# Input transfers of 16 tiles in place of 8 in the first three row groups of a two-sided matmul kernel

## The chip, the cores and the metric

The kernel runs on one core of a Trainium2 chip. The metric is the device time of one execution in microseconds (us), the median of several executions.

## The reference

Two sparse 0/1 matrices of 1024 rows and 5128 features are multiplied by one weight matrix, mixed by side, and sent through three small layers:

```python
def _L0_rec_ref(us, them, w_in, b_in, W_ft, b_ft, W1, b1, W2, b2, Wo, bo):
    w = w_in @ W_ft + b_ft          # (1024, 5128) @ (5128, 128)
    b = b_in @ W_ft + b_ft
    l0 = us * jnp.concatenate([w, b], axis=1) + them * jnp.concatenate([b, w], axis=1)
    l0 = jnp.clip(l0, 0.0, 1.0)
    l1 = jnp.clip(l0 @ W1 + b1, 0.0, 1.0)     # 256 -> 32
    l2 = jnp.clip(l1 @ W2 + b2, 0.0, 1.0)     # 32 -> 32
    return l2 @ Wo + bo                        # 32 -> 1
```

All arrays are float32, so the two inputs together hold 42 MB; with the weights some 44.8 MB are read.

## The kernel before

The host lays the inputs out features first. A tile is 128 features (one per partition) by 512 columns: 256 rows of each of the two inputs. A group is 256 rows and 40 such tiles; there are four groups. The last 8 features of the 5128 and the bias go through a short matmul (L292) ahead of everything. The first three groups are called `x_main`, the last `x_last`; the last one is stored as two halves of 128 rows, so that it has 80 half tiles of 256 columns.

**The ring.** `x_ring` (L110) holds exactly one group, 40 tiles of 2 KB per partition, 80 KB in all. A tile of the next group goes where the tile of the same number of the group before was. SyncE issues every input transfer from one queue. For group 0 it issues six without a wait (L192 to L197, cuts `FIRST_CUTS`), with the weights in two transfers between them. For groups 1 and 2 (L198 to L202) each transfer first waits in `tiles_free` (L184 to L190) until the tiles that it overwrites have been converted by VectorE and checked by ScalarE. Group 1 goes by `WHOLE_PARTS` (five transfers, four of 8 tiles and one of 32 to 40), group 2 by `PARTS` (six). The last group goes in 16 pieces that shrink toward the end (`CUTS`, L50; L203 to L206).

**ScalarE** (L259) reads the low 16 bits of each value and adds them up, one instruction for each part of the cuts, as a check that the inputs have nothing there. It waits for the part's transfer (L262, L269, L274).

**VectorE** (`convert`, L383 to L387) turns two tiles (a unit, 1024 columns) at a time into the matmul's format, into one of five buffers `x_unit`; it waits for the transfer that the unit is in (L436, L443, L458), and until TensorE has used the unit five before. In group 0 it also splits the weights of every four tiles into a high and a low part (`split_weights`, L377 to L381), between the units. Written into its order are the mix of the group before after unit 3 (L445 to L448; it waits until TensorE has finished that group), and the clips and the copy of the small layers after units 7, 11 and 15. In the last group the mix of group 2 comes after the second and the fourth unit (`MIX_AFTER`).

**TensorE** (`multiply`, L280 to L287) does two matmuls of each tile, with the high and the low weights (L284, L285), so four of 512 columns for a unit, in order; it waits for each unit's conversion. The small layers of the group before (L295, L305, L309, L312) are put behind units 5, 9 and 13. After the last half tile come the mix, the layers and the check's total for the last 128 rows, then the store.

At the end (L213 on) stands a branch for inputs that do have low bits; it is not entered here.

The numbers that set the cuts:

```python
FIRST_CUTS = (0, 4, 8, 16, 24, 32, 40)
PART_CUTS = (0, 8, 16, 24, 32, 36, 40)
WHOLE_PARTS = PARTS[:-2] + [(PART_CUTS[-3], PART_CUTS[-1])]
CUTS = (0, 8, 16, 24, 32, 40, 48, 56, 62, 67, 70, 73, 75, 77, 78, 79, 80)
```

Of the kernel before, what the change touches and what calls it, by code (L numbers as in the profile page):

```python
# [30 lines left out]
FULL = GROUPS - 1  # L31
# [6 lines left out]
UT = 2  # L38
# [42 lines left out]

FIRST_CUTS = (0, 4, 8, 16, 24, 32, 40)
FIRST = list(zip(FIRST_CUTS, FIRST_CUTS[1:]))

PART_CUTS = (0, 8, 16, 24, 32, 36, 40)
PARTS = list(zip(PART_CUTS, PART_CUTS[1:]))


WHOLE_PARTS = PARTS[:-2] + [(PART_CUTS[-3], PART_CUTS[-1])]
CHECKS = len(FIRST) + (FULL - 1) * len(PARTS) + len(PIECES)  # L90


# [9 lines left out]
def build(nc, x_main, x_last, x_rem, w_main, small, row, out):  # L102
    with ExitStack() as ctx:
        def sb(name, shape, dt=F32):
            return ctx.enter_context(nc.sbuf_tensor(name, shape, dt))

        def sem(name):
            return ctx.enter_context(nc.semaphore(name))
# [21 lines left out]
        mixed = sb("mixed", [P, GC])  # L130
# [15 lines left out]
        def half_bank(h):  # L146
            return ft[:, FULL + h, 0:HC]

        x_landed = [sem(f"x_landed{c}") for c in range(len(PARTS))]
        first_landed = [sem(f"first_landed{k}") for k in range(len(FIRST))]  # L150
        piece_landed = [sem(f"piece_landed{k}") for k in range(len(PIECES))]
        w_landed = [sem(f"w_landed{k}") for k in range(len(W_FIRST))]
        checked = sem("checked")
# [28 lines left out]
        @block.sync  # L182
        def _(sp):
            def tiles_free(r, end):  # L184

                sp.wait_ge(converted, UNITS * (r - 1) + -(-end // UT))
                if r == 1:
                    sp.wait_ge(checked, sum(a < end for a, _ in FIRST))
                else:
                    sp.wait_ge(checked, len(FIRST) + len(PARTS) * (r - 2) + sum(a < end for a, _ in PARTS))  # L190

            for k, (a, b) in enumerate(FIRST):  # L192
                if k < len(W_FIRST):
                    c, d = W_FIRST[k]
                    sp.dma_start(w_sb[:, c:d], w_main[:, c:d]).then_inc(w_landed[k], 16)  # L195
                sp.dma_start(x_ring[:, GC * a:GC * b],  # L196
                             x_main[0, :, a:b].rearrange("p t n -> p (t n)")).then_inc(first_landed[k], 16)  # L197
            for r in range(1, FULL):  # L198
                for c, (a, b) in enumerate(PARTS if r == FULL - 1 else WHOLE_PARTS):
                    tiles_free(r, b)  # L200
                    sp.dma_start(x_ring[:, GC * a:GC * b],
                                 x_main[r, :, a:b].rearrange("p t n -> p (t n)")).then_inc(x_landed[c], 16)  # L202
            for k, (a, b) in enumerate(PIECES):  # L203
                tiles_free(FULL, -(-b // 2))
                sp.dma_start(x_ring[:, HC * a:HC * b],
                             x_last[:, HC * a:HC * b]).then_inc(piece_landed[k], 16)  # L206

            sp.wait_ge(y_ready, GROUPS)
            sp.dma_start(out, y_sb[:, :]).then_inc(out_stored, 16)
            sp.wait_ge(redo_known, 1)  # L210
            general = sp.value_load(redo[:, :], min_val=0, max_val=1)
            sp.wait_ge(out_stored, 16)
            with sp.If(general != 0):  # L213
                halves = x_last.rearrange("p (h t n) -> p h t n", h=2, n=HC)
                for c in range(SLOTS):
                    for a in (0, T // 2):
                        sp.dma_start(x_full[:, c, a:a + T // 2],
                                     x_main[0, :, T * c + a:T * c + a + T // 2]).then_inc(again_landed[c], 16)
                with sp.Fori(1, FULL) as g:
                    for c in range(SLOTS):  # L220
                        sp.wait_ge(again_used[c], g)
                        for a in (0, T // 2):
                            sp.dma_start(x_full[:, c, a:a + T // 2],
                                         x_main[g, :, T * c + a:T * c + a + T // 2]).then_inc(again_landed[c], 16)
                for c in range(SLOTS):
                    sp.wait_ge(again_used[c], FULL)
                    for h in range(2):
                        sp.dma_start(x_full[:, c, :, HC * h:HC * h + HC],
                                     halves[:, h, T * c:T * c + T]).then_inc(again_landed[c], 16)
                sp.wait_ge(y_ready, 2 * GROUPS)  # L230
                sp.dma_start(out, y_sb[:, :]).then_inc(out_stored, 16)
                sp.wait_ge(out_stored, 32)
# [16 lines left out]
        @block.scalar  # L249
        def _(act):  # L250
            act.dma_start(small_sb[:, :], small).then_inc(small_landed, 16)
            act.wait_ge(ones_set, 1)
            act.dma_start(xr_sb[0:P:APART, :], x_rem).then_inc(rem_landed, 16)
            act.dma_start(row_sb[:, :].rearrange("o (k n) -> o k n", k=SPREAD), row[:, :, 0:ROW]).then_inc(row_landed, 16)

            def sum_low(buf, a, b, place):

                low = x_ring[:, a:b].bitcast(U16)[:, 0::2]
                nc.scalar.activation(low_copy[:, buf, 0:b - a], low, ACT.Copy, accum_out=place).then_inc(checked, 1)  # L259

            for k, (a, b) in enumerate(FIRST):
                act.wait_ge(first_landed[k], 16)  # L262
                if k >= 2:
                    act.wait_ge(checked, k - 1)
                sum_low(k % 2, GC * a, GC * b, low_sums[:, k:k + 1])
            with act.Fori(1, FULL) as r:
                for c, (a, b) in enumerate(PARTS):
                    i = len(PARTS) * (r - 1) + len(FIRST) + c
                    act.wait_ge(x_landed[c], 16 * r)  # L269
                    act.wait_ge(checked, i - 1)  # L270
                    sum_low(c % 2, GC * a, GC * b, low_sums[:, bass.ds(i, 1)])
            for k, (a, b) in enumerate(PIECES):
                i = CHECKS - len(PIECES) + k
                act.wait_ge(piece_landed[k], 16)  # L274
                act.wait_ge(checked, i - 1)
                sum_low(k % 2, HC * a, HC * b, low_sums[:, i:i + 1])
# [88 lines left out]
        def _(dve):  # L365
            nc.vector.memset(xr_sb[:, :], 1.0).then_inc(ones_set, 1)
            nc.vector.memset(ones_row[:, :], 1.0).then_inc(ones_set, 1)
            nc.vector.memset(ones_col[:, :], 1.0).then_inc(ones_set, 1)
            nc.vector.memset(mixed[:, 0:1], 0.0).then_inc(x_landed[len(PARTS) - 1], 16)

            def split_weights(i):

                w = w_sb[:, WT * i:WT * i + WT].rearrange("p t m -> p (t m)")
                high = w_high[:, WT * i:WT * i + WT].rearrange("p t m -> p (t m)")
                low = w_low[:, WT * i:WT * i + WT].rearrange("p t m -> p (t m)")
                dve.wait_ge(w_landed[[a <= WT * i < b for a, b in W_FIRST].index(True)], 16)
                nc.vector.tensor_scalar(w_cut[:, i % 2].bitcast(U32), w.bitcast(U32), HIGH_BITS, None,  # L377
                                        ALU.bitwise_and).then_inc(w_masked, 1)
                dve.wait_ge(w_masked, i + 1)
                nc.vector.tensor_copy(high, w_cut[:, i % 2]).then_inc(w_split, 1)  # L380
                nc.vector.tensor_tensor(low, w, w_cut[:, i % 2], ALU.subtract).then_inc(w_split, 1)  # L381
# [50 lines left out]
            for u in range(UNITS):  # L432
                if u % (WT // UT) == 0:
                    split_weights(u // (WT // UT))
                if UT * u in FIRST_CUTS:
                    dve.wait_ge(first_landed[FIRST_CUTS.index(UT * u)], 16)  # L436
                convert(u, u % BUFFERS, UNIT * u, UNIT * (u + 1), u >= BUFFERS)
            dve.wait_ge(ut_spread, 1)

            with dve.Fori(1, FULL) as r:  # L440
                for u in range(UNITS):
                    if UT * u in PART_CUTS:
                        dve.wait_ge(x_landed[PART_CUTS.index(UT * u)], 16 * r)  # L443
                    convert(UNITS * r + u, u % BUFFERS, UNIT * u, UNIT * (u + 1))
                    if u == 3:  # L445
                        dve.wait_ge(unit_used, UNITS * r)
                        for i in range(4):
                            mix(i, r - 1, ft[:, r - 1], (r - 1) * GR, GR)  # L448
                    if u == 7:
                        clip_l1(r - 1)  # L450
                    if u == 11:
                        clip_l2(r - 1)
                    if u == 15:
                        copy_y(r - 1, r - 1)
# [87 lines left out]
```

## Time and profile before

| | |
|---|---|
| median of 3 runs | 119.09 us (118.78 to 119.18) |
| the profiled execution's own time | 118.52 us |
| its span in the profile | 116.7 us |
| TensorE busy | 94.3 us (81%) |
| VectorE busy | 79.2 us (68%) |
| ScalarE busy | 78.4 us (67%) |
| DMA queue of SyncE | 44.57 MB, 91.4% of the span of 16 engines |

The span runs from the first to the last instruction in the trace; the execution's own time has 1.8 us more around it. Busy times of the engines overlap. TensorE's matmuls are pipelined: a matmul of 512 columns is listed as 0.39 us long, while the next one starts 0.23 us later, so its rate is read from the distance of starts.

### The profile page before, as it was taken

The numbers are of one execution on the slowest core, as the hardware profiler recorded it, in microseconds if no ns is written. First come the engines' busy times: TensorE is split into PE (matmuls) and PEld (weight loads), VectorE is DVE, ScalarE is ACT, GpSimd is POOL, SyncE is SP. The second block draws the span as 40 slices with busy tenths as digits, with TensorE's granted clock in tenths as the row PEclk, the third lists the DMA queues.
The fourth block names the chain that finished last, engine by engine and source line by source line (L and its number), as shares of the span: only waits on it lengthen the run. The fifth ranks groups of instructions, "written<-read, shape, count | busy, mean of one in ns | idle before, by whom it ended". The sixth has DMA issues, their size and how long they took to land.

```text
span 116.7 us, 1573 instructions
## 1 busy us (share of the span) xinstructions
PE 94.3 (81%) x516; PEld 72.1 (62%) x516; DVE 79.2 (68%) x151; ACT 78.4 (67%) x69; POOL 4.9 (4%) x15
## 2 busy tenths in 40 slices
PE   0049257899888895999989698999999999999951
PEld 0045044676555583767568465676689889899930
DVE  1449282999999997472744797456658955796561
ACT  0333061958759594875959669596998887799900
POOL 1266000000000000000000000000000000000000
PEclk9999955579999999999999999999999999999995
DMA  3999999999999999999999999999999999999100
GB/s 73 430 455 399 444 427 438 432 421 416 438 449 416 421 427 424 427 421 433 433 427 421 427 438 427 427 410 416 424 424 421 413 421 421 414 403 366 41 0 10
DMA packets 5279, 44.85 MB, mean 384 GB/s; under 512 B 612, under 2 KB 1144, under 8 KB 2072
## 3 DMA queue, kind: packets, MB, share of 16 engines
q1 hardware_dynamic: 5048, 44.57, 91.4%
q10 hardware_dynamic: 224, 0.19, 0.5%
q8 instruction: 4, 0.07, 0.2%
q14 instruction: 3, 0.02, 0.1%
HBM read 44.75 MB, written 0.00 MB: 384 GB/s over the span
## 4 chain that ended last, share of the span: by engine, by line
DMA 50%; PE 28%; DVE 13%; issue 5%; SPq 2%; ACT 0%; DVEq 0%; ACTq 0%
DMA x_ring<-x_main 50%; PE ft L284 13%; PE ft L285 12%; DVE x_unit L387 7%; DVE w_low L381 2%; PE bc L295 1%; SPq L196 1%; DVE mixed L413 1%; PE bc L305 1%; DVE w_high L380 1%; SPq L195 1%; PE bc L309 1%; PE bc L312 1%; DVE by_side L406 1%; DVE by_side L377 1%
## 5 line engine op out<-in xcount | busy, mean ns | idle before, releaser
L259 ACT ACTIVATE low_copy<-x_ring 128x2048 uint8<-128x2048 uint16 (+6 forms) x34 | 75.0, 2208 | 29.9 <-DMA x_ring<-x_main 27.0
L284 PE MATMUL ft<-x_unit,w_high 128*128 128x512 f32 (+1 forms) x200 | 71.8, 375 | 11.2 <-DVE x_unit L387 10.9
L285 PE MATMUL ft<-x_unit,w_low 128*128 128x512 f32 (+1 forms) x200 | 68.6, 359 | 0.0
L387 DVE CAST x_unit<-x_ring 128x1024 fp32r<-128x1024 f32 (+3 forms) x85 | 53.9, 681 | 21.1 <-DMA x_ring<-x_main 15.3
L284 PEld LDWEIGHTS ft<-x_unit,w_high 128*128 128x128 f32 x200 | 39.2, 196 | 24.5 <-issue 8.6
L285 PEld LDWEIGHTS ft<-x_unit,w_low 128*128 128x128 f32 x200 | 39.4, 197 | 4.5
L292 PE MATMUL ft<-xr_sb,small_sb 32*128 32x512 f32 (+1 forms) x10 | 2.1, 945 | 7.3 <-DMA xr_sb<-x_rem 7.3
L381 DVE TENSOR_TENSOR w_low<-w_sb,by_side 128x512 fp32r<-128x512 f32 x10 | 6.8, 684 | 0.0
L259 ACT ACTIVATION_READ_ACCUMULATOR low_copy<-x_ring 128x1 f32 (+1 forms) x34 | 6.4, 187 | 0.0
L377 DVE TENSOR_SCALAR by_side<-w_sb 128x512 uint32<-128x512 uint32 x10 | 4.2, 418 | 3.2 <-DMA w_sb<-w_main 3.2
L292 PEld LDWEIGHTS ft<-xr_sb,small_sb 32*128 32x128 f32 x10 | 1.2, 312 | 7.5 <-issue 7.3
L380 DVE CAST w_high<-by_side 128x512 fp32r<-128x512 f32 x10 | 4.3, 427 | 0.3
L295 PEld LDWEIGHTS bc<-ones_row,row_sb 1*128 1x128 f32 (+1 forms) x24 | 2.6, 148 | 2.7 <-issue 2.1
L295 PE MATMUL bc<-ones_row,row_sb 1*128 1x64 f32 (+1 forms) x24 | 4.2, 265 | 0.0
L259 ACT ACT_TABLE_LOAD x1 | 1.3, 1283 | 2.7 <-issue 2.7
L413 DVE TENSOR_TENSOR mixed<-by_side 128x512 f32<-128x512 f32 (+1 forms) x5 | 2.9, 580 | 0.1
L422 DVE TENSOR_SCALAR l<-bc 128x64 f32<-128x64 f32 x4 | 0.9, 222 | 2.9 <-PE bc L305 2.9
L426 DVE TENSOR_SCALAR l<-bc 128x64 f32<-128x64 f32 x4 | 0.9, 224 | 2.7 <-PE bc L309 2.7
L247 POOL PARTITION_BROADCAST ut<-row_sb x1 | 2.5, 2512 | 1.0 <-DMA row_sb<-row 1.0
L305 PE MATMUL bc<-l,small_sb 128*32 128x64 f32 x64 | 1.8, 225 | 0.9 <-DVE l L417 0.9
L430 DVE COPY y_sb<-bc 4x64 f32 (+1 forms) x4 | 0.8, 210 | 2.3 <-PE bc L312 2.3
L406 DVE TENSOR_TENSOR by_side<-ft,ut 128x512 f32<-128x512 f32 x2 | 1.4, 692 | 1.4 <-PE ft L285 1.4
(24 smaller groups left out, 15.9 us busy)
## 6 DMA issues: line engine op xcount, KB each, us to landing
x_ring<-x_main SPq DMA_DIRECT2D x13, 2048.0 KB, 21.1
x_ring<-x_last SPq DMA_DIRECT2D x7, 1024.0 KB, 18.5
x_ring<-x_main SPq DMA_DIRECT2D x4, 1024.0 KB, 16.4
w_sb<-w_main SPq DMA_DIRECT2D x1, 2048.0 KB, 11.0
x_ring<-x_last SPq DMA_DIRECT2D x1, 768.0 KB, 19.9
x_ring<-x_last SPq DMA_DIRECT2D x2, 384.0 KB, 20.4
x_ring<-x_last SPq DMA_DIRECT2D x1, 640.0 KB, 20.1
w_sb<-w_main SPq DMA_DIRECT2D x1, 512.0 KB, 3.9
```

The lines of the kernel that those rows point to most:

```text
L259: nc.scalar.activation(low_copy[:, buf, 0:b - a], low, ACT.Copy, accum_out=place).then_inc(checked, 1)
L284: nc.tensor.matmul(bank, w_high[:, w0 + t], x[:, t], start=False, stop=False)
L285: mm = nc.tensor.matmul(bank, w_low[:, w0 + t], x[:, t], start=False, stop=stop and t == tiles - 1)
L292: nc.tensor.matmul(bank, small_sb[rows, WR_AT:WR_AT + L1], xr_sb[rows, a:b], start=True, stop=False)
L295: nc.tensor.matmul(head_sums(i), head_bias[i], ones_row[:, :], start=True, stop=False)
L305: mm = nc.tensor.matmul(sums[L2 * q:L2 * q + L2], w1[side], x, start=False, stop=side == 1)
L377: nc.vector.tensor_scalar(w_cut[:, i % 2].bitcast(U32), w.bitcast(U32), HIGH_BITS, None, ALU.bitwise_and).then_inc(w_masked, 1)
L380: nc.vector.tensor_copy(high, w_cut[:, i % 2]).then_inc(w_split, 1)
L381: nc.vector.tensor_tensor(low, w, w_cut[:, i % 2], ALU.subtract).then_inc(w_split, 1)
L387: nc.vector.tensor_copy(x_unit[:, buf, 0:b - a], x_ring[:, a:b]).then_inc(converted, 1)
L406: nc.vector.tensor_tensor(by, sums, of, ALU.mult).then_inc(mix_step, 2)
L413: nc.vector.tensor_tensor(rows(mixed[:, 0:2 * n]), us, them[:, :, ::-1], ALU.add).then_inc(mix_step, 1)
```

## The change

Transfers and their consumers get separate cuts. The transfers of group 0 become 0:4, 4:8, 8:24, 24:40; those of group 1 0:16, 16:32, 32:40; those of group 2 0:16, 16:32, 32:36, 36:40. A transfer of 16 tiles has rows of 32 KB per partition and 4 MB in all, where one of 8 tiles has 16 KB and 2 MB. The parts that ScalarE checks, the units that VectorE converts and their order stay; each waits for the transfer that it now lies in. A transfer still waits until all the tiles that it overwrites are free. The last group and the weights' transfers are untouched.

```diff
+FIRST_LOAD_CUTS = (0, 4, 8, 24, 40)
+FIRST_LOADS = list(zip(FIRST_LOAD_CUTS, FIRST_LOAD_CUTS[1:]))
 PART_CUTS = (0, 8, 16, 24, 32, 36, 40)
 PARTS = list(zip(PART_CUTS, PART_CUTS[1:]))
-WHOLE_PARTS = PARTS[:-2] + [(PART_CUTS[-3], PART_CUTS[-1])]
+LOAD_CUTS = (0, 16, 32, 36, 40)
+LOADS = list(zip(LOAD_CUTS, LOAD_CUTS[1:]))
+WHOLE_LOADS = LOADS[:-2] + [(LOAD_CUTS[-3], LOAD_CUTS[-1])]
+
+def load_of(tile, loads):
+    return [a <= tile < b for a, b in loads].index(True)
...
-            for k, (a, b) in enumerate(FIRST):
+            for k, (a, b) in enumerate(FIRST_LOADS):
...
-                for c, (a, b) in enumerate(PARTS if r == FULL - 1 else WHOLE_PARTS):
+                for c, (a, b) in enumerate(LOADS if r == FULL - 1 else WHOLE_LOADS):
                     tiles_free(r, b)
...
             for k, (a, b) in enumerate(FIRST):
-                act.wait_ge(first_landed[k], 16)
+                act.wait_ge(first_landed[load_of(a, FIRST_LOADS)], 16)
...
-                    act.wait_ge(x_landed[c], 16 * r)
+                    act.wait_ge(x_landed[load_of(a, LOADS)], 16 * r)
...
-                if UT * u in FIRST_CUTS:
-                    dve.wait_ge(first_landed[FIRST_CUTS.index(UT * u)], 16)
+                if UT * u in FIRST_LOAD_CUTS:
+                    dve.wait_ge(first_landed[FIRST_LOAD_CUTS.index(UT * u)], 16)
...
-                    if UT * u in PART_CUTS:
-                        dve.wait_ge(x_landed[PART_CUTS.index(UT * u)], 16 * r)
+                    if UT * u in LOAD_CUTS:
+                        dve.wait_ge(x_landed[LOAD_CUTS.index(UT * u)], 16 * r)
```

## Rows read from the trace of the kernel before

**Rows 1.** The page, part 2: the span in 40 slices of 2.92 us

```profile
PEclk9999955579999999999999999999999999999995
DMA  3999999999999999999999999999999999999100
GB/s 73 430 455 399 444 427 438 432 421 416 438 449 416 421 427 424 427 421 433 433 427 421 427 438 427 427 410 416 424 424 421 413 421 421 414 403 366 41 0 10
```

**Rows 2.** The chain of waits in order of time: start us, us, what

```profile
59.01 20.58 DMA x_ring<-x_main
79.69 0.70 DVE x_unit L387
80.44 0.50 PE ft L284
```

**Rows 3.** Timeline of ScalarE, the checks of 8 tiles: start, us, what, [idle before]

```profile
20.03 3.62 ACT L259 ACTIVATE low_copy<-x_ring 128x4096 uint8<-128x4096 uint16 x1 [2.89 <-DMA x_ring<-x_main]
24.93 3.62 ACT L259 ACTIVATE low_copy<-x_ring 128x4096 uint8<-128x4096 uint16 x1 [1.19 <-DMA x_ring<-x_main]
...
34.71 3.62 ACT L259 ACTIVATE low_copy<-x_ring 128x4096 uint8<-128x4096 uint16 x1 [1.18 <-DMA x_ring<-x_main]
...
69.90 3.62 ACT L259 ACTIVATE low_copy<-x_ring 128x4096 uint8<-128x4096 uint16 x1 [1.09 <-DMA x_ring<-x_main]
...
79.69 3.62 ACT L259 ACTIVATE low_copy<-x_ring 128x4096 uint8<-128x4096 uint16 x1 [1.18 <-DMA x_ring<-x_main]
...
83.31 1.90 ACT L259 ACTIVATE low_copy<-x_ring 128x2048 uint8<-128x2048 uint16 x1
```

**Rows 4.** Timeline of ScalarE, last group: checks of pieces of 1 MB

```profile
89.54 1.91 ACT L259 ACTIVATE low_copy<-x_ring 128x2048 uint8<-128x2048 uint16 x1 [0.45 <-DMA x_ring<-x_last]
...
99.50 1.91 ACT L259 ACTIVATE low_copy<-x_ring 128x2048 uint8<-128x2048 uint16 x1 [0.47 <-DMA x_ring<-x_last]
```

**Rows 5.** Timeline of TensorE, groups 2 and 3

```profile
77.58 0.43 PE L295 MATMUL bc<-ones_row,row_sb 1*128 1x64 f32 x2
...
78.19 0.48 PE L284 MATMUL ft<-x_unit,w_high 128*128 128x512 f32 x1
...
82.89 0.50 PE L284 MATMUL ft<-x_unit,w_high 128*128 128x512 f32 x1
...
88.47 0.28 PE L284 MATMUL ft<-x_unit,w_high 128*128 128x256 f32 x1
...
99.95 0.39 PE L284 MATMUL ft<-x_unit,w_high 128*128 128x256 f32 x1
...
110.49 0.28 PE L285 MATMUL ft<-x_unit,w_low 128*128 128x256 f32 x1
```

**Rows 6.** Busy time by stretch: PE, PEld, DVE, ACT, POOL, PEclk, DMA share, GB/s

```profile
14.00:20.00 6.00, 3.75 (x8) 2.49 (x8) 2.66 (x5) 2.01 (x2) 0.00 (x0) 0.55 0.99 422
20.00:25.00 5.00, 4.13 (x10) 3.31 (x11) 4.90 (x10) 3.79 (x3) 0.00 (x0) 0.52 1.03 439
```

**Rows 7.** Timeline of VectorE: start, us, what, [idle before]

```profile
20.03 1.29 DVE L387 CAST x_unit<-x_ring 128x1024 fp32r<-128x1024 f32 x2 [2.20 <-DMA x_ring<-x_main]
...
38.24 1.29 DVE L387 CAST x_unit<-x_ring 128x1024 fp32r<-128x1024 f32 x2
...
65.02 2.50 DVE L387 CAST x_unit<-x_ring 128x1024 fp32r<-128x1024 f32 x4 [2.41 <-DMA x_ring<-x_main]
67.44 0.69 DVE L408 TENSOR_TENSOR by_side<-ft,ut 128x512 f32 x1
...
69.82 2.49 DVE L387 CAST x_unit<-x_ring 128x1024 fp32r<-128x1024 f32 x4
```

**Rows 8.** Timeline of TensorE: restarts after a pause, and the rates behind them

```profile
15.97 0.77 PE L284 MATMUL ft<-x_unit,w_high 128*128 128x512 f32 x1 [3.57 <-DVE x_unit L387]
...
24.42 0.57 PE L284 MATMUL ft<-x_unit,w_high 128*128 128x512 f32 x1
...
46.09 0.50 PE L284 MATMUL ft<-x_unit,w_high 128*128 128x512 f32 x1 [1.31 <-DVE x_unit L387]
```

More of the change, by code:

```diff
@@ L147, in half_bank @@
             return ft[:, FULL + h, 0:HC]
-        x_landed = [sem(f"x_landed{c}") for c in range(len(PARTS))]
-        first_landed = [sem(f"first_landed{k}") for k in range(len(FIRST))]
+        x_landed = [sem(f"x_landed{c}") for c in range(len(LOADS))]
+        first_landed = [sem(f"first_landed{k}") for k in range(len(FIRST_LOADS))]
         piece_landed = [sem(f"piece_landed{k}") for k in range(len(PIECES))]
@@ L368, in _ @@
             nc.vector.memset(ones_col[:, :], 1.0).then_inc(ones_set, 1)
-            nc.vector.memset(mixed[:, 0:1], 0.0).then_inc(x_landed[len(PARTS) - 1], 16)
+            nc.vector.memset(mixed[:, 0:1], 0.0).then_inc(x_landed[len(LOADS) - 1], 16)
             def split_weights(i):
```

## The prediction

> **What bounds the kernel now.** I read the page's slices first. The DMA engines are busy from the second slice to the 37th, at 400 to 455 GB/s, and the data stops about 8 us before the span's end [rows 1]. So the stream of inputs sets the pace for most of the kernel. The chain of waits then says where that stops: it ends its DMA part with the transfer of tiles 24 to 32 of group 2, which lands at 79.69, and from there it runs through VectorE's cast into TensorE [rows 2]. TensorE's timeline shows what follows. From 82.89 to 88.47 it does the last six units of group 2 without a pause, 0.93 us a unit, and from 99.95 to 110.49 the last 88 matmuls of the last group start 0.12 us apart, back to back [rows 5]. The pieces of the last group land 2.49 us apart (99.50 less 89.54, over four) [rows 4], and one of them is 16 matmuls, 1.94 us of TensorE's time, plus a small layer now and then. TensorE is thus barely faster than the stream, and enters the last group already about 1 us behind it. It has no waits for data there that it could give up. The kernel is bound by the stream up to 79.69, and by TensorE from there: **whatever makes TensorE end group 2 later makes the kernel end later by the same amount.**
>
> **The change part by part.**
>
> *Rate of the stream.* Checks of 8 tiles start when their 2 MB have landed: 20.03 and 24.93 in group 0, 69.90 and, two transfers on, 79.69 in group 2, so 4.90 us for each 2 MB [rows 3]. Two pieces of 1 MB, with rows half as long, take 4.98 [rows 4]. With s for 1 MB and F for what a transfer costs besides, s + F = 2.49 and 2s + F = 4.895 (half of 79.69 less 69.90), so F is 0.085 us. Up to tile 32 of group 2 the change does with six transfers what took twelve, so it saves six times F, 0.51 us. The bounds: nothing, if what was gained between 8 and 16 KB isn't gained again; and at most 1.4 us. The latter comes from group 1 and 2: from 34.71 to 79.69 nine transfers took 44.98 us, where nine times 4.895 is 44.06 [rows 3], so 0.92 us were lost in places that I can't name, and if long transfers saved those too it would be 0.51 + 0.92. I take 0.51, from the rows nearest to it. The landing that the end hangs on is then at 79.18, but it is now that of tiles 16 to 32.
>
> *What is still to be done when it lands.* Before, at 79.69 units 12 to 19 were left; 8 to 11 had been done while the transfer was on its way. Now 8 to 11 wait with it. Four units more at 0.93 are 3.72 us, and with them comes the small layer behind unit 9, which took 0.61 us (77.58 to 78.19) [rows 5]. Together **+4.33 us** on TensorE, with 0.51 less for the earlier landing: it ends group 2 at 88.47 + 3.82 = 92.29. VectorE isn't in the way: its casts run at about 0.62 us (2.50 for four) [rows 7], against 0.93 for TensorE.
>
> *The last group.* Its pieces are issued and land as before or 0.5 us sooner. TensorE's 22 us of work from 88.47 to 110.49 [rows 5] are moved whole. The mix of group 2, on VectorE, waits for the end of that group on TensorE, so its two short stops move too, and so do the last mix and layers. ScalarE has two checks of 3.62 and two of 1.90 behind the landing, so it reaches the first piece at 79.18 + 11.04 = 90.2, in place of 87.1 (from 83.31 two of 1.90) [rows 3]. It is 3.1 us late but takes 1.91 for a piece where 2.49 pass [rows 4], so it has caught up after some six pieces. That costs nothing as long as the pieces are this long; if ScalarE did end last, only the 0.2 us to the next reduction would hang on it.
>
> *Groups 0 to 2.* In group 0 VectorE paces the work: a pair of units with its weight split takes 2.60 us (20.03 to 38.24 in seven steps) [rows 7]. It begins at 24.85 in place of 20.03, so it ends 4.8 us later, at 44.3. That is hidden behind group 1's first landing, due at 34.71 - 0.17 + 9.71 = 44.25, or up to 0.92 later with the lost time above. SyncE issues later, since 16 tiles must be free: group 1's tiles 0 to 16 at 28.8 (units 4 to 7 converted, 24.85 + 2.60 + 1.29), tiles 16 to 32 at 39.2, tiles 32 to 40 at 44.4. The stream still has work until 34.5, 44.3 and 54.0. Group 2's first transfer needs both checks of group 1's first, 44.25 + 7.6 = 51.9, and the queue reaches to 58.9. The smallest reserve is about 5 us, so the stream does not run dry. If a reserve were gone, each us without data would be a us in the end. SyncE's six issues fewer and its own waits cost nothing under the same reserve.
>
> *Is TensorE ready at 79.9?* Group 2's tiles 0 to 16 land at 69.5. VectorE casts four units (2.50), then mixes (67.44 to 69.82, 2.38 us) [rows 7] and casts the fifth by 75.0. TensorE does units 4 to 7 and a small layer by 79.4. The 16 to 32 are converted from 79.9 on. It is ready with 0.5 us to spare.
>
> The sum: 118.52 + 4.33 - 0.51 = 122.34 us for an execution like the profiled one. That one is 0.57 us below the median of the runs, so the median is forecast at **122.9 us**, 3.2% slower.
>
> **The rivals.**
>
> *The clock.* After a pause of 3.57 us TensorE came back at 15.97 at a granted clock of 0.55, the 1.2 GHz level, and stayed there until 24.42 [rows 6, 8]; after one of 1.31 us, at 46.09, it kept 2.4 GHz [rows 1, 8]. The change makes pauses longer: about 6 us in group 0 (harmless, VectorE paces there) and about 2.2 us ahead of group 2. (Group 1's tiles 16 to 32 land two and a half transfers of 9.71 ahead of 79.18, at 54.9; 0.75 to the first matmul as in [rows 2], twelve units and two small layers end at 68.0; group 2's first matmul is at 69.5 + 0.75 = 70.2.) Between the two cases nothing is measured. If the clock falls there for 8.45 us, half of it, 4.2 us, is lost. The mix stops TensorE for 1 us anyway and 0.5 is to spare, so 2.7 remain: 125.6 us. If it falls for 3.5 us, 0.3 remain. The first pause that I know to be harmless is half as long, the harmful one 1.4 times as long. Chance 0.10.
>
> *The stream runs dry.* Against it stand the reserves of 5 us; for it, that they were near 20 us before (the chain's transfer took 20.58 us from issue to landing [rows 2]) and that all 16 engines must be kept fed. A gap of 1 us at each of the two tightest issues gives 124.9. Chance 0.06.
>
> *Not slower, since long rows are much faster.* Between 20.03 and 79.69 twelve transfers moved 25.2 MB in 59.66 us, 422 GB/s. To make up 4.33 us, the same bytes would have to take 55.3 us, 455 GB/s, which the best single slice had and no two in a row [rows 1]. That is the point from which it decides, 0.72 us for each transfer saved, where the rows show 0.085. At 465 GB/s it takes 54.1 us, and the sum is 117.9 us at the median. For it speaks only that longer rows did gain a little. Chance 0.05, with 0.03 more for a landing somewhere between that ends within 0.3% of the time before (about what a measurement of this kernel can tell from no change).
>
> The Trainium skill's page "DMA: Bandwidth & Descriptors" (sections "Anatomy of one DMA — SWDGE (gpsimd) path" and "Rules for kernel authors") speaks for that rival: each DMA there has a fixed part of about 2.0 us besides bytes over 436 GB/s, measured on the queue of GpSimd, and many small transfers are better joined. As an estimate from that page, six fixed parts saved would be 12 us, and the sum 110.9 us instead of 122.9. The trace does not agree for transfers that stand in a queue: their landings are 4.90 us apart, of which 0.085 is not bytes.
>
> *The change does not do what it says.* If a transfer of 32 KB rows were cut into the same packets as before, the 0.51 us would not come, and the late landing would stay: 123.4 us. It is inside the forecast's own range.
>
> **How the numbers follow.** Forecast, a late TensorE with a small gain in rate, 0.76: from 121.4 (3.82 less 0.92 for the lost places, on the profiled time) to 123.4 (no gain). Clock 0.10, dry stream 0.06, faster 0.05, within 0.3% 0.03. Slower by over 0.3% is the sum of the first three, 0.92. The range begins at 121.3 and reaches to 124.6, over the shorter clock and stream cases; it leaves out the fast cases and the worst of the slow ones.
>
> **What would show it.** Right: checks of tiles 16 to 32 of group 2 start near 79.2 and TensorE goes through units 8 to 19 without a pause from about 79.9 to 92.3. Its first matmul of 256 columns is then near 92.3, matmuls start 0.12 us apart from there to 114.3, and VectorE waits less for pieces in the last group. DMA stays at nine tenths or more, at 420 to 435 GB/s. Wrong: a slice of DMA below nine tenths between 25 and 100 us; a granted clock near 0.5 behind 70 us; pauses of TensorE in the last group, which would mean that the lateness is taken up there; or a landing of tiles 16 to 32 before 76 us.

## The result, and the profile after

The changed kernel takes 122.76 us at the median of 6 runs (122.66 to 123.14), the kernel before 118.93 on the same chip (118.59 to 119.18). The ratio is 1.0334, with a 95% interval of 1.0312 to 1.0356: **3.3% slower**, against a forecast of 122.9 us. Ratios here and below leave disturbed executions out; for three of the kernels that matters (g2_only_16_32, g2_12_12, changed_half_last), and the times of their executions are given.

The profiled execution has a span of 121.1 us and takes 122.88. Its slices (the page, part 2) answer to [rows 1]:

```profile
PEclk9999967855999999999999977999999999999995
DMA  3999998989898989899989899999999999960000
GB/s 79 423 443 414 468 487 379 487 346 520 346 520 346 520 346 517 346 422 422 498 379 487 379 476 390 395 419 425 417 425 422 417 420 403 400 221 2 0 0 9
```

The data stops in the 36th slice of 3.03 us, near 108 us, as it did before in the 37th of 2.92, though the span is 4.4 us longer: it is not the stream that became longer. The rates swing between 346 and 520 GB/s. By finer stretches (columns as in [rows 6]) the DMA share itself goes above one:

```profile
44.00:46.00 2.00, 2.00 (x10) 1.66 (x9) 1.99 (x5) 1.77 (x1) 0.00 (x0) 1.00 1.21 524
46.00:48.00 2.00, 2.00 (x10) 1.65 (x10) 1.97 (x5) 2.00 (x3) 0.00 (x0) 1.00 0.80 336
```

A busy share of 1.21 cannot be one, so short stretches are not to be read here; it looks as if the view books the long rows unevenly. That the rows did get longer is seen in the packets of SyncE's queue (the page, part 3): 5048 before, 4184 after, 144 fewer for each of the six transfers saved. So the rival that the change does not do what it says falls. Over 2.92 to 78.80 us the rates are near each other; the first line is of the kernel before, the second of the changed one, from two answers:

```profile
2.92:78.80 75.88, 60.59 (x261) 43.00 (x262) 53.77 (x95) 49.77 (x31) 4.47 (x9) 0.93 1.01 428
```

```profile
2.92:78.80 75.88, 56.44 (x239) 41.07 (x239) 50.63 (x89) 45.40 (x29) 4.67 (x9) 0.91 1.01 430
```

The landings, as starts of ScalarE's checks, answer to [rows 3]:

```profile
24.62 3.62 ACT L270 ACTIVATE low_copy<-x_ring 128x4096 uint8<-128x4096 uint16 x1 [7.71 <-DMA x_ring<-x_main]
...
34.34 3.62 ACT L270 ACTIVATE low_copy<-x_ring 128x4096 uint8<-128x4096 uint16 x1 [2.40 <-DMA x_ring<-x_main]
...
44.23 3.62 ACT L270 ACTIVATE low_copy<-x_ring 128x4096 uint8<-128x4096 uint16 x1 [2.58 <-DMA x_ring<-x_main]
...
55.25 3.62 ACT L270 ACTIVATE low_copy<-x_ring 128x4096 uint8<-128x4096 uint16 x1 [3.71 <-DMA x_ring<-x_main]
...
69.94 3.62 ACT L270 ACTIVATE low_copy<-x_ring 128x4096 uint8<-128x4096 uint16 x1 [3.59 <-DMA x_ring<-x_main]
...
79.57 3.62 ACT L270 ACTIVATE low_copy<-x_ring 128x4096 uint8<-128x4096 uint16 x1 [2.31 <-DMA x_ring<-x_main]
```

Group 2's tiles 16 to 32 land at 79.57; before, 24 to 32 did at 79.69. The same bytes are there at the same time, but 16 tiles of them come at once. TensorE's timeline, which answers to [rows 5], shows what that does:

```profile
80.43 0.39 PE L296 MATMUL ft<-x_unit,w_low 128*128 128x512 f32 x1
80.66 0.40 PE L295 MATMUL ft<-x_unit,w_high 128*128 128x512 f32 x1
...
92.75 0.39 PE L296 MATMUL ft<-x_unit,w_low 128*128 128x512 f32 x1
92.98 0.28 PE L295 MATMUL ft<-x_unit,w_high 128*128 128x256 f32 x1
...
115.00 0.28 PE L296 MATMUL ft<-x_unit,w_low 128*128 128x256 f32 x1
```

Unit 8 starts at 80.66. The last group starts at 92.98 where it was 88.47, **4.51 us later**, and its last matmul at 115.00 where it was 110.49, again 4.51 later. Nothing is taken up in between. (Before 80.66 there is no pause either: TensorE had just ended unit 7.) SyncE issued the three transfers of group 1 and the first of group 2 at 28.55, 38.97, 44.18 and 51.62, within 0.3 us of the forecast.

The granted clock has a dip that the kernel before did not have. TensorE waits 2.10 us for group 2, and comes back at half the clock:

```profile
70.71 0.67 PE L295 MATMUL ft<-x_unit,w_high 128*128 128x512 f32 x1 [2.10 <-DVE x_unit L398]
71.17 0.63 PE L296 MATMUL ft<-x_unit,w_low 128*128 128x512 f32 x1
71.60 0.63 PE L295 MATMUL ft<-x_unit,w_high 128*128 128x512 f32 x1
...
74.68 0.39 PE L295 MATMUL ft<-x_unit,w_high 128*128 128x512 f32 x1
74.91 0.40 PE L296 MATMUL ft<-x_unit,w_low 128*128 128x512 f32 x1
```

Starts are 0.43 us apart until 74.2, the 1.2 GHz level, and 0.23 from 74.7 on, the 2.4 GHz level. That is the short form of the clock rival.

### The profile page after: what moved, and what is told of

Same layout as the page of the kernel before. It is cut to its first block, busy times and chain, and to the rows that moved or that the text cites. A ratio compares the mean times of both kernels' runs of the same rounds, so it can differ in the third digit from the quotient of the medians.

```text
span 121.1 us, 1559 instructions
## 1 busy us (share of the span) xinstructions
PE 94.7 (78%) x516; PEld 74.1 (61%) x516; DVE 78.4 (65%) x151; ACT 76.8 (63%) x69; POOL 5.1 (4%) x15
## 3 DMA queue, kind: packets, MB, share of 16 engines
q1 hardware_dynamic: 4184, 44.57, 87.5%
## 4 chain that ended last, share of the span: by engine, by line
DMA 46%; PE 34%; DVE 8%; issue 7%; SPq 2%; ACT 0%; ACTq 0%; DVEq 0%
DMA x_ring<-x_main 46%; PE ft L295 16%; PE ft L296 15%; DVE x_unit L398 4%; PE bc L306 2%; PE bc L316 1%; PE bc L320 1%; SPq L207 1%; DVE mixed L424 1%; SPq L206 1%; DVE by_side L417 1%; PE bc L323 1%; DVE by_side L421 1%; DVE w_low L392 0%; ACT low_copy L270 0%
## 5 line engine op out<-in xcount | busy, mean ns | idle before, releaser
L296 PE MATMUL ft<-x_unit,w_low 128*128 128x512 f32 (+1 forms) x200 | 70.0, 366 | 0.0
L398 DVE CAST x_unit<-x_ring 128x1024 fp32r<-128x1024 f32 (+3 forms) x85 | 51.1, 656 | 19.0 <-DMA x_ring<-x_main 17.8
L295 PEld LDWEIGHTS ft<-x_unit,w_high 128*128 128x128 f32 x200 | 40.0, 200 | 26.5 <-issue 14.0
L296 PEld LDWEIGHTS ft<-x_unit,w_low 128*128 128x128 f32 x200 | 40.2, 201 | 5.1
L388 DVE TENSOR_SCALAR by_side<-w_sb 128x512 uint32<-128x512 uint32 x10 | 6.3, 632 | 3.3 <-DMA w_sb<-w_main 3.3
L419 DVE TENSOR_TENSOR by_side<-ft,ut 128x512 f32 (+1 forms) x3 | 2.1, 687 | 1.7 <-PE ft L296 1.7
```

Source lines behind the costliest of these rows:

```text
L295: nc.tensor.matmul(bank, w_high[:, w0 + t], x[:, t], start=False, stop=False)
L296: mm = nc.tensor.matmul(bank, w_low[:, w0 + t], x[:, t], start=False, stop=stop and t == tiles - 1)
L398: nc.vector.tensor_copy(x_unit[:, buf, 0:b - a], x_ring[:, a:b]).then_inc(converted, 1)
```

## The experiments

The theory at this point: TensorE gets group 2 too late and has no slack behind it. The rivals: the later issues in groups 0 and 1 do the harm; or the clock carries most of it. All kernels have the change's separate cuts for transfers and for what waits on them. Where a group joins transfers that another group keeps apart, small writes of VectorE raise the semaphores (the counters that engines wait on) that no transfer raises there. The lines beginning with "group 2:" are not code but give the cuts of its transfers in short. Unless said otherwise, groups 0 and 1 then have their transfers of before.

### Group 2 undone (g2_8)

```diff
-LOAD_CUTS = (0, 16, 32, 36, 40)
+LOAD_CUTS = (0, 8, 16, 24, 32, 36, 40)
+WHOLE_CUTS = (0, 16, 32, 40)
```

> Groups 0 and 1 keep the transfers of 16 tiles, group 2 gets its six of 8, 8, 8, 8, 4 and 4 tiles back. Theory A (TensorE gets group 2 too late, and nothing before group 2 matters): TensorE's first matmul of 256 columns is back near 88.5 us, four transfers saved give 0 to 0.3 us, time 118.6 to 119.1 us. Rival B (the later issues of groups 0 and 1, and VectorE's late end of group 0, starve or delay the rest): 121 us or more stays, with DMA below nine tenths in a slice.

Measured: 118.72 us against 118.60, ratio 1.0013 (1.0001 to 1.0025). The first matmul of 256 columns is at 88.81. **All but some 0.1% of the loss is group 2's.** The 16-tile transfers of groups 0 and 1 cost at most a quarter of a percent by that interval, and bring nothing. Rival B falls.

### One long transfer in group 2 (g2_only_0_16, g2_only_16_32)

```diff
-group 2: (0, 8, 16, 24, 32, 36, 40)
+group 2: (0, 16, 24, 32, 36, 40)      g2_only_0_16
+group 2: (0, 8, 16, 32, 36, 40)       g2_only_16_32
```

> All transfers as in the kernel before, but tiles 0 to 16 of group 2 in one of 16 tiles (16 to 24 and 24 to 32 stay apart). In the changed kernel TensorE ran without a wait from 70.7 us on, so theory A': either of group 2's two long transfers is enough alone, since 20 units and three small layers are 20.3 us of work, and begun at 70.2 they end at 91 to 92.5, time 121.5 to 122.8 us. Rival C (the loss hangs on the landing of tiles 16 to 32 alone, as the prediction had it): TensorE has caught up by then, time 119 us.

Measured: 123.19 us, ratio 1.0389 (1.0355 to 1.0423), 0.4 us above the range of theory A'. Rival C falls: the landing of 0 to 16 is enough by itself. TensorE's timeline of this kernel:

```profile
70.70 0.79 PE L302 MATMUL ft<-x_unit,w_high 128*128 128x512 f32 x1 [5.89 <-DVE x_unit L406]
...
93.03 0.28 PE L302 MATMUL ft<-x_unit,w_high 128*128 128x256 f32 x1
```

It begins group 2 at 70.70 and ends it 22.3 us later without another wait, as the changed kernel does from 70.71. So when the changed kernel's second long transfer lands, TensorE is still busy with the first, and the two do not add up. Here too the clock was low after the pause (0.58 in 70 to 75 us), so this run alone does not part the late landing from the clock; changed_filled below does.

> All transfers as in the kernel before, but tiles 16 to 32 of group 2 in one of 16 tiles. Theory A: four units and a small layer more are left when it lands at 79.7, so TensorE ends group 2 at 92.8 in place of 88.5, time 123.2 us against 118.9. Rival B: 119 us, as groups 0 and 1 are untouched.

Measured: 126.53, 126.86, 126.70 and 124.56 us, where 123.2 was expected. The direction was right, but at the median some 3.4 us more were lost than the four units explain, 1.4 us in the fastest execution, and more than the full change loses. The profile is of the one that took 126.53. The stretches of this kernel (columns as in [rows 6]) show where:

```profile
75.00:80.00 5.00, 0.48 (x3) 0.05 (x1) 0.36 (x1) 0.35 (x1) 0.00 (x0) 0.85 0.97 413
80.00:85.00 5.00, 4.61 (x12) 3.26 (x12) 2.14 (x4) 5.00 (x3) 0.00 (x0) 0.50 1.02 423
85.00:90.00 5.00, 5.00 (x16) 4.03 (x17) 2.68 (x6) 5.00 (x5) 0.00 (x0) 0.62 1.01 419
```

TensorE had done tiles 0 to 16 early, waited 4.91 us, and came back at 80.39 at a granted clock of 0.50, the 1.2 GHz level, until 88.7. This time the slow stretch lies where no slack covers it.

### The clock by itself (g2_16_32_filled, changed_filled)

TensorE's loop over groups 1 and 2 is unrolled, and matmuls that nobody reads fill the pause:

```diff
-            with pe.Fori(1, FULL) as r:
+            for r in range(1, FULL):
                 for u in range(UNITS):
+                    if r == FULL - 1 and u == FILL_AT:
+                        for _ in range(FILL):
+                            nc.tensor.matmul(bc[:, 2, 64:512], w_high[:, 0],
+                                             w_high.rearrange("p t m -> p (t m)")[:, 0:448], start=True, stop=True)
```

> The kernel that merges only tiles 16 to 32 of group 2, with 22 matmuls of 448 columns that nobody reads put ahead of unit 8 of group 2, some 4.4 us of work in a pause of 4.9; TensorE's loop over groups 1 and 2 is unrolled for it. Theory (the time above the expected 123.2 is the clock's, which stood at 0.50 in 80 to 85 us after that pause): granted clock 1.0 in 80 to 90, TensorE's first matmul of 256 columns near 92.8 in place of 96.6, time 122.6 to 123.3 us. Rival (late data costs more than the four units for another reason): it stays at 126 to 127 us.

Measured: 123.00 us (122.89 to 123.15), ratio 1.0366 (1.0345 to 1.0387). The clock no longer falls, and late data costs what was worked out:

```profile
80.00:85.00 5.00, 4.52 (x21) 3.40 (x21) 3.85 (x9) 5.00 (x3) 0.00 (x0) 1.00 1.01 421
85.00:90.00 5.00, 5.00 (x25) 3.73 (x24) 3.45 (x7) 5.00 (x5) 0.00 (x0) 1.00 1.01 421
```

Useless work made this kernel 3.6 us faster at the median; against the fastest execution without it, 124.56, it is 1.6 us. TensorE reaches the last group at 93.07 in place of 96.64. The unrolled loop was not timed without the filler, so its own share is not shown; the clock and the 3.57 us in the trace fit the difference.

> The changed kernel with 10 such matmuls, 2 us, ahead of unit 0 of group 2, in a pause of 2.1. Theory (the clock cost the change little, since the mix stops TensorE anyway): granted clock 1.0 in 70 to 75, TensorE ends group 2 at 92.6 in place of 93.0, time 122.2 to 122.8 us. Rival (the clock carries most of the change's loss): 119 to 120 us.

Measured: 122.74 us (122.56 to 123.26), ratio 1.0357 (1.0329 to 1.0385), the same as the changed kernel's 1.0334. The clock stays at 1.00 in 70 to 75 us, and the last group starts at 92.75 in place of 92.98. In the full change the clock cost 0.23 us in the trace and nothing that timing can tell. The rival that it carries the loss falls.

This trace also shows why the first landing is enough alone. At full clock TensorE is through unit 3 early and then waits, as unit 4 is converted only after VectorE's mix. Its last matmul of unit 7 starts at 79.88, so it is through at 80.1, 0.2 us before it can start unit 8:

```profile
75.37 0.50 PE L300 MATMUL ft<-x_unit,w_high 128*128 128x512 f32 x1 [0.89 <-DVE x_unit L408]
...
79.88 0.39 PE L301 MATMUL ft<-x_unit,w_low 128*128 128x512 f32 x1
80.30 0.50 PE L300 MATMUL ft<-x_unit,w_high 128*128 128x512 f32 x1
```

So with the first long transfer alone TensorE would come to unit 8 near 80.1, as an estimate from these rows, and with the second alone it came to it at 80.58 (g2_16_32_filled): nearly the same. g2_only_0_16 started it at 80.71. By the same estimate 0.6 us of that are the clock's, and the rest of its loss is the late landing and the mix behind it, which the 20.3 us of work behind its expected range left out.

### A dose between (g2_12_12)

```diff
-group 2: (0, 8, 16, 24, 32, 36, 40)
+group 2: (0, 8, 20, 32, 36, 40)
```

> As the kernel before, but group 2 in transfers of 8, 12, 12, 4 and 4 tiles. Theory A, a dose between: two units more are left when tiles 20 to 32 land at 79.7, so 1.7 to 1.9 us more, time 120.6 to 120.9 us. If the loss came in a step (a clock that falls, a stall of the queue) it is 118.9 or 122.8 us.

Measured: 123.08, 120.24, 121.39 and 121.37 us, ratio 1.0200 (1.0159 to 1.0242). The lowest is a little under the expected 120.6 to 120.9, the others are above. The profile is of the execution that took 123.08, and there the clock fell:

```profile
70.00:75.00 5.00, 2.03 (x7) 1.71 (x8) 2.54 (x5) 2.69 (x1) 0.00 (x0) 0.92 1.05 452
75.00:80.00 5.00, 5.00 (x27) 3.42 (x26) 1.85 (x5) 1.34 (x3) 0.00 (x0) 0.50 0.93 392
80.00:85.00 5.00, 5.00 (x22) 3.83 (x21) 2.42 (x7) 5.00 (x3) 0.00 (x0) 0.90 1.02 424
```

After a pause of 3.08 us TensorE restarted at full rate, and the clock fell a microsecond into the work, at 74.2. A dose in the middle gives a loss in the middle, but the size is blurred by the clock, so this run supports the theory without measuring its slope.

### TensorE taken out of the end (before_half_last, changed_half_last)

Both leave out the 80 matmuls with the low weights in the last group:

```diff
-                    nc.tensor.matmul(bank, w_high[:, w0 + t], x[:, t], start=False, stop=False)
-                    mm = nc.tensor.matmul(bank, w_low[:, w0 + t], x[:, t], start=False,
-                                          stop=stop and t == tiles - 1)
+                    mm = nc.tensor.matmul(bank, w_high[:, w0 + t], x[:, t], start=False,
+                                          stop=not low and stop and t == tiles - 1)
+                    if low:
+                        mm = nc.tensor.matmul(bank, w_low[:, w0 + t], x[:, t], start=False,
+                                              stop=stop and t == tiles - 1)
```

> The transfers of the kernel before, the matmuls with the low weights left out in the last group, so that TensorE has 9.6 us less to do there and its end is set by the last pieces' landing. Last cast ends near 110.0 as before, time 118.2 to 118.7 us.

> The transfers of the changed kernel, the same matmuls left out in the last group. Theory (the change only makes TensorE late, and the stream is not slower): TensorE has caught up before the last pieces, time within 0.5 us of the kernel before with the same part left out, 118.0 to 118.8 us. Rival (the stream or VectorE ends later with the long transfers): 120 us or more.

Measured: 118.79 us (118.39 to 119.10), ratio 1.0014 (0.9999 to 1.0029), with the transfers of before; 118.46 us, ratio 0.9959 (0.9943 to 0.9976), with the changed ones. Of the latter's ten executions six took 117.86 to 118.55, and four 120.73 to 121.04. The ratio is that of the six. No trace shows why the four took longer; their mean granted clock was 0.88 to 0.91, that of the six 0.91 to 0.92. In the profiled ones, the last mix starts at 110.95 and 110.43 us:

```profile
110.95 0.69 DVE L424 TENSOR_TENSOR by_side<-ft,ut 128x512 f32<-128x512 f32 x1 [0.55 <-PE ft L299]
```

```profile
110.43 0.69 DVE L424 TENSOR_TENSOR by_side<-ft,ut 128x512 f32<-128x512 f32 x1 [0.55 <-PE ft L299]
```

With less work in the last group, the changed transfers are no longer slower in those six executions; they are about half a microsecond faster. So what they lose there, they lose through TensorE's lateness. That the stream became shorter by that half microsecond is not shown: g2_8 and long_then_fine, with the same long transfers in groups 0 and 1, gained nothing, and before_half_last is itself a little slow: in its trace group 1's tiles 24 to 32 land at 55.68 where the kernel before has 55.22, though its first check was 0.2 us sooner. The first of the pair shows the other side: the kernel before gains nothing from 9.6 us less work, because the last landing stands right behind TensorE. So the stream and TensorE both hold the end there: less work of TensorE gains nothing, more lateness costs all of it.

### Looking for a faster version (g2_fine, g2_fine_all, long_then_fine)

```diff
-group 2: (0, 8, 16, 24, 32, 36, 40)
+group 2: (0, 8, 16, 20, 24, 28, 32, 36, 40)           g2_fine
+group 2: (0, 4, 8, ..., 36, 40)                       g2_fine_all
+groups 0 and 1 as changed, group 2 as g2_fine         long_then_fine
```

> The transfers of the kernel before, but tiles 16 to 32 of group 2 in four of 4 tiles instead of two of 8 (checks still of 8). Theory A read the other way: less is left when each lands, so TensorE ends group 2 about 1 us sooner, near 87.4, three transfers more cost 0 to 0.3 us, and the last pieces' landing then holds the end: 118.3 to 118.8 us, 0 to 0.4 us faster. Rival (8 KB rows slow the stream): 119 us or more.

> As g2_fine, and tiles 0 to 16 of group 2 in four of 4 tiles too. Units 0 and 1 start 2.4 us sooner; the end hangs on the last pieces' landing, so nothing beyond g2_fine: 118.3 to 118.9 us.

> Groups 0 and 1 with the transfers of 16 tiles of the change, group 2 with 8, 8, then 4 tiles. If the long rows make the stream 0.2 to 0.3 us shorter and TensorE is not late any more, the end comes with the last landing: 118.0 to 118.6 us, up to 0.6 us faster than before. Rival (nothing is gained on the stream): as g2_8, 118.7 us.

Measured against 118.81: 118.90 (ratio 1.0006, 0.9993 to 1.0018), 119.15 (1.0018, 1.0002 to 1.0034) and 119.00 us (1.0013, 0.9999 to 1.0027). None is faster, and the gain that I expected of the first and the third did not come. In g2_fine TensorE does reach the last group a little sooner, and now waits there:

```profile
88.22 0.39 PE L299 MATMUL ft<-x_unit,w_high 128*128 128x256 f32 x1 [0.20 <-DVE x_unit L403]
90.71 0.39 PE L299 MATMUL ft<-x_unit,w_high 128*128 128x256 f32 x1 [0.32 <-DVE x_unit L403]
93.20 0.39 PE L299 MATMUL ft<-x_unit,w_high 128*128 128x256 f32 x1 [0.31 <-DVE x_unit L403]
```

The waits are 2.49 us apart, the pace of the pieces. Before the change TensorE and the stream are balanced within some tenths of a microsecond: finer transfers meet the stream, coarser ones meet TensorE.

## Why the prediction held, and which of its steps missed

**The bound.** Right for lateness. "Whatever makes TensorE end group 2 later makes the kernel end later by the same amount": 4.51 us at 92.98, 4.51 at 115.00. Undone in group 2, the loss is gone (g2_8); with TensorE relieved behind it, too (six of ten executions of changed_half_last). But "by TensorE from there" was too much: before_half_last shows that the stream held the end as well.

**What is left when it lands.** The sum, +4.33, was right (from unit 8 to the last group 12.32 us, where from unit 12 it had been 8.03); the story of it was incomplete. It had TensorE through unit 7 at 79.4, ready with 0.5 us to spare, and then four units behind. At full clock 0.2 us were to spare (changed_filled, unit 7 ended at 80.1); the landing of tiles 0 to 16 came at 69.94 where it was put at 69.5, and unit 4 began at 75.37. With the dip of the clock nothing was: TensorE ended unit 7 at 80.6, with unit 8 already there. Two causes that lie one behind the other, each enough alone, made the loss (g2_only_0_16 at 123.19, g2_16_32_filled at 123.00). The prediction saw only the second. By its reasoning one would split tiles 16 to 32 again and keep 0 to 16 together; g2_only_0_16, which does that, is as slow as the change.

**The stream's gain.** Mis-sized. The forecast was 0.51 us up to the decisive landing, which came 0.12 us sooner. Not even that is the long transfers' doing: the first check, ahead of any of them, was 0.22 us sooner (14.91 and 15.13), and from there to the landing it took 64.66 us against 64.56. Two of the long transfers took 9.72 us (24.62 to 34.34) and 9.63 (69.94 to 79.57), about the 9.71 worked out. But 44.23 to 55.25 took 11.02, where the kernel before lost its time one step sooner (9.79 in the same place, 10.72 for the 4 MB ahead of it). From 34.71 to 55.22 before, and 34.34 to 55.25 after, 8 MB took 20.51 and 20.91 us. That is 0.93 above four times 4.895, and 1.49 above twice 9.71, so the lost time grew by 0.56 and ate the gain. In the other traces this stretch took 20.65 to 21.16 us with short transfers and 20.53 to 20.87 with long ones: it varies by more than the long ones could save in it. What takes the extra microsecond in group 1 stays open.

**The ledger in the trace.** Forecast +3.82; 0.39 for the landing, 0.34 for unit 8 at 80.66 in place of 80.32 (0.75 after the landing), and 0.04 less for the rest: +4.51. The 0.34 is the clock's: in changed_filled unit 8 starts at 80.30. The profiled pair rose by 4.36 (118.52 to 122.88), the median by only 3.83, as the profiled execution of before was 0.41 below its median and that of the changed kernel 0.12 above. That the median met the forecast's 3.82 to a hundredth is luck: two terms were off by 0.39 and 0.34 the same way, and the choice of the profiled execution hid it.

**Supply, VectorE, ScalarE.** Right. SyncE's issues came when worked out. ScalarE reached the first piece at 90.58 (forecast 90.2) and was level with the kernel before at the seventh (101.95 and 101.98), where the forecast said some six.

**The clock.** The rival came true in its short form, after a pause of 2.10 us, forecast at 2.2. The chance of 0.10 was too low for the dip. Its price, put at 0.3 us, was 0.23. The pause of 3.57 us is 1.6 times the 2.2 us expected, not 1.4, and the harmless one 0.6 of it.

**Signs.** Two of the signs of being wrong came. A granted clock near 0.5 behind 70 us did mean the clock rival, in its short form. DMA slices below nine tenths were to mean a dry stream, and that reading was wrong: from 18 to 70 us about every second slice is at eight tenths, while all landings but the one at 55.25 were on time and the transfers were issued when worked out.

**Slips in the sums.** Sixteen matmuls 0.12 us apart are 1.92 us, not 1.94. The 110.9 us of the rival of faster rows takes 12 us off a sum that has 0.51 off already; it would be 111.4. Neither changes the forecast.

## What to carry to other kernels

A longer transfer costs its consumer the wait for its last byte. That is free where the consumer has slack behind it (groups 0 and 1) and costs the whole extra work where the consumer runs back to back to the end (group 2). So look for the last stretch in which the consumer still waits, and ask what would be left in its hands when that data lands; then ask it again of the transfer before, since the same loss can hang on two landings in turn. When queued transfers already land at 4.90 us for 2 MB with 0.085 us of overhead each, joining them has next to nothing to give.

## What the runs showed of the hardware

A pause can cost more than its length. After pauses of 5.89, 4.91 and 2.10 us (of matmuls as the trace has them) TensorE came back at 1.2 GHz for 3.6, 8.3 and 3.5 us, after one of 3.08 it came back fast and fell 1.2 us later, and after one of 1.31 [rows 8] it kept 2.4 GHz. So the length of the slow stretch does not follow the length of the pause. The stretch of 8.3 us cost 3.6 us, and 22 matmuls that nobody reads, 4.62 us in the trace, took that back. The Trainium skill's page "TensorE: Matmul & The Clock Gate" (section "Why this matters for your kernels") says to leave no long idle gaps between bursts of matmuls. These traces agree, and here 2.10 us was long enough. Its section "Part 1: The HAM clock gate" says that how many matmuls run at the low clock at a kernel's start varies from run to run. The runs of g2_12_12 look like that in the middle of a kernel: they took 120.24 to 123.08 us, with the lowest mean granted clock (0.947, the others 0.959 to 0.964) in the slowest.

The price of lateness thus depends on what the engine did while it waited, and on where the slow stretch falls: g2_only_0_16 paused longest, but VectorE's mix stops TensorE behind that pause anyway (0.89 us at full clock in changed_filled), so part of the slow stretch was hidden there. The full change hands over both halves late and keeps TensorE busy at 80 us; merging only the second half lets TensorE idle just ahead of it, and costs some 4 us more than the full change at the median (126.6 against 122.8 us), and 1.8 in its fastest execution (124.56).
